# Attention scores on 32-row tiles, with the causal mask added in VectorE's row minimum

**Profiler page.** One profiled execution on the slowest core, in us unless ns is written; L12 is line 12 of the kernel. 1 busy time (PEld: TensorE's weight loads), 2 busy tenths in 40 slices (PEclk: granted clock), 3 DMA queues, 4 the chain that ended last, 5 costly groups with the idle time before them and its releaser, 6 DMA issues. The chain is left out here.

```text
span 917.2 us, 22100 instructions
## 1 busy us (share of the span) xinstructions
PE 791.1 (86%) x6384; PEld 495.0 (54%) x6384; DVE 561.6 (61%) x1388; ACT 420.3 (46%) x1086; POOL 398.6 (43%) x405
## 2 busy tenths in 40 slices
PE   4889999999778969999992699999698969999992
PEld 4556666665544644444461577767564544444462
DVE  3355454555458447878827476676659447877835
ACT  2344444444231137777740355445232137777740
POOL 1023232232222347777720366556412347777730
PEclk9999999999989989999997899999969989999997
DMA  8500000000012919999104000000013919999106
GB/s 313 207 1 1 1 0 0 0 0 1 1 46 69 360 56 322 392 392 378 45 3 183 0 2 0 1 0 0 1 46 96 353 37 323 383 390 383 49 3 229
DMA packets 52929, 116.18 MB, mean 127 GB/s; under 512 B 9740, under 2 KB 14794, under 8 KB 52320
## 3 DMA queue, kind: packets, MB, share of 16 engines
q1 hardware_dynamic: 43808, 98.18, 29.1%
q0 software_dynamic: 9024, 16.82, 5.3%
HBM read 107.33 MB, written 15.47 MB: 134 GB/s over the span
## 5 line engine op out<-in xcount | busy, mean ns | idle before, releaser
L690 POOL TENSOR_TENSOR prob<-prob,rinv 128x512 f32<-128x512 f32 (+1 forms) x128 | 105.3, 826 | 188.8 <-DVE rinv L834 188.3
L1355 POOL DMA_INDIRECT y_rows<-y,dest x94 | 104.2, 1108 | 72.5 <-ACT y L1523 51.8
L1408 PE MATMUL banks<-w,xgT 128*32 x376 | 128.6, 465 | 2.6 <-DVE lane L1566 2.1
L1413 PE MATMUL banks<-lane,xgT 128*32 128x352 f32 x1128 | 130.1, 465 | 0.0
L630 ACT ACTIVATE prob<-S,nmax 128x128 f32<-128x128 f32 (+1 forms) x256 | 104.9, 418 | 53.1 <-DVE nmax L828 52.4
L459 PE MATMUL S<-kT,qT 128*128 (+2 forms) x512 | 120.0, 344 | 6.1 <-ACT qT L609 4.5
L958 POOL DMA_INDIRECT xg<-xn_rows,ids x94 | 107.2, 1140 | 40.3 <-issue 24.7
L1566 DVE COPY lane<-w 128x704 f32 x188 | 95.0, 545 | 20.0 <-issue 17.0
L843 DVE COPY probT<-T 128x512 f32<-128x512 f32 (+1 forms) x128 | 70.3, 550 | 47.0 <-PE T L479 46.6
L1444 PE MATMUL banks<-lane,hTs 128*32 128x256 f32 x1128 | 97.4, 380 | 0.0
L1439 PE MATMUL banks<-w,hTs 128*32 x376 | 96.2, 379 | 0.0
(11 more groups left out here) (188 smaller groups left out, 1430.4 us busy)
## 6 DMA issues: line engine op xcount, KB each, us to landing
w<-w_dram SPq DMA_DIRECT2D x120, 352.0 KB
w<-w_dram SPq DMA_DIRECT2D x120, 256.0 KB
w<-y_rows SPq DMA_DIRECT2D x16, 512.0 KB, 7.4
w_wq_nopeT<-wq_nopeT_dram SPq DMA_DIRECT2D x1, 2048.0 KB, 9.6
w_wo_a<-wo_a_dram SPq DMA_DIRECT2D x1, 2048.0 KB, 16.2
xn_rows<-xn SPq DMA_DIRECT2D x2, 1024.0 KB, 4.4
w_se_up<-se_up_dram SPq DMA_DIRECT2D x1, 1536.0 KB, 18.7
xg<-xn_rows,ids POOLq DMA_INDIRECT x94
```

The source lines that it names most:

```text
L690: pool.tensor_tensor(prob[:, p % 4, :, 0:w], prob[:, p % 4, :, 0:w], rinv[:, i, 2 * p:2 * p + 2].unsqueeze(2).broadcast_to([P, 2, w]), ALU ...
L1355: pool.indirect_dma_start(g["y_dram"], bass.IndirectOffsetOnAxis(ap=dest[:, k:k + 1].bitcast(U32), axis=0), y[:, k % YD, :], None, bounds_ ...
L1408: pe.matmul(G[p % 2][0:SLOT, s, 0:2 * INTER], xgT[:, p % 2, s, c, 0:SLOT], w13[:, bass.ds(at[k], 1), c, :].rearrange("p a n -> p (a n)"), ...
L1413: last = pe.matmul(G[p % 2][rows, s, 0:2 * INTER], xgT[:, p % 2, s, c, rows], lane13[:, k % LANE_DEPTH, lane - 1, c, :], start=(c == 0), s ...
```

**Timings so far.**

| | before |
|---|---|
| device time, median of 3 runs | 921.14 us (917.48 to 922.47) |
| profiled execution, its time | 919.07 us |
| profiled execution, its span | 917.2 us |
| TensorE matmul / weight load busy | 791.1 / 495.0 us |
| VectorE / ScalarE / GpSimd busy | 561.6 / 420.3 / 398.6 us |
| first attention's pairs, from the span's start | about 45 to 208 us |
| second attention's pairs | about 518 to 653 us |
| GpSimd's spreading in the second (L699) | 32.1 us, 31 operations |
| granted TensorE clock in both stretches | 1.00 |

**Computes.**

```python
B, S, _ = hidden_states.shape
def proj(W):
    y = jnp.einsum('bsh,oh->bso', hidden_states, W)
    return y.reshape(B, S, NH, HD).transpose(0, 2, 1, 3)     # NH = 16, HD = 16
q, k, v = (proj(Wq), proj(Wk), proj(Wv))
q = q * cos + rotate_half(q) * sin
k = k * cos + rotate_half(k) * sin
scores = jnp.einsum('bhqd,bhkd->bhqk', q, k) / math.sqrt(HD)
causal = jnp.triu(jnp.ones((S, S), bool), k=1)
scores = jnp.where(causal, -jnp.inf, scores)
attn = jax.nn.softmax(scores, axis=-1)
out = jnp.einsum('bhqk,bhkd->bhqd', attn, v)
out = out.transpose(0, 2, 1, 3).reshape(B, S, H)
return jnp.einsum('bsh,oh->bso', out, Wo)
```

**Change tried.**

- Both attentions: no mask matmul. VectorE does, for each head, one tensor_tensor_reduce: -(score + mask), written to the probabilities' buffer in SBUF, and the row minimum of it beside it. ScalarE takes the exponential from that buffer with scale -1. The score banks are free once VectorE is done.
- Both: the loop over sequences is unrolled.
- Second attention: the 128 query rows are four groups of 32 (two heads each). ScalarE copies the queries twice, with the other head's 16 rows multiplied by zero. A score is a product over 32 rows on a 32-row tile of the array; two pairs are issued together, alternating between two row groups. They are issued after the transposes of pairs 1, 4, 5 and 7.

```diff
-    SPREAD_AT = [3, 5, 6, 7]
+    ROWS = 2 * HD
+    AHEAD = {1: (0, 6), 4: (1, 0), 5: (1, 2), 7: (1, 4)}
...
-            with eng.Fori(0, BATCH - 1) as b:
+            for b in range(BATCH):
                 slot(b, 0, True)
-                slot(b, 1, True)
-            slot(BATCH - 1, 0, True)
-            slot(BATCH - 1, 1, False)
+                slot(b, 1, b + 1 < BATCH)
...
                 def scores(b, i, p):
-                    if not (isinstance(b, int) and b == i == 0 and p < 4):
-                        pe.wait_ge(exp_done, pair(b, i, p) - 4)
-                    if not latent and p % 2 == 0:
-                        pe.wait_ge(spread, 4 * (2 * b + i) + p // 2 + 1)
+                    if pair(b, i, p) > 4:
+                        pe.wait_ge(max_done, pair(b, i, p) - 4)
                     w = (i + 1) * P
                     for j in range(2):
                         h = 2 * p + j
-                        to = S[p % 4][:, j * 256:j * 256 + w]
-                        pe.matmul(to, qT[:, i, h, :], k_slice(b, i, h // 8), start=True, stop=True)
-                        last = pe.matmul(S[p % 4][:, j * 256 + i * P:j * 256 + w], g["mask"][:, 0, :],
-                                         g["mask"][:, 1, :], start=False, stop=True, skip_group_check=True)
+                        last = pe.matmul(S[p % 4][:, j * 256:j * 256 + w], qT[:, i, h, :], k_slice(b, i, h // 8),
+                                         start=True, stop=True)
                     last.then_inc(scored, 1)
+                def scores_abreast(b, i, p):
+                    for q in (p, p + 1):
+                        if pair(b, i, q) > 4:
+                            pe.wait_ge(max_done, pair(b, i, q) - 4)
+                    w = (i + 1) * P
+                    for j in range(2):
+                        for q in (p, p + 1):
+                            rows = slice(ROWS * (q % 4), ROWS * (q % 4 + 1))
+                            last = pe.matmul(S[q % 4][:, j * 256:j * 256 + w], qT[rows, i, 2 * j + q // 4, :],
+                                             kT[rows, q // 4, b * SEQ:b * SEQ + w], start=True, stop=True,
+                                             tile_position=(ROWS * (q % 4), 0))
+                            if j == 1:
+                                last.then_inc(scored, 1)
...
                             turn_probs(b, i, p, nxt)
-                            if p < PAIRS - 4:
+                            if not latent:
+                                if p in AHEAD:
+                                    following, q = AHEAD[p]
+                                    if not following:
+                                        scores_abreast(b, i, q)
+                                    elif nxt:
+                                        next_scores(b, i, q, nxt)
+                            elif p < PAIRS - 4:
                                 scores(b, i, p + 4)
...
                         act.wait_ge(turned, use.written)
-                        act.activation(qc[:, :, :], T[use.bank][:, 0:2 * P].rearrange("p (k n) -> p k n", k=2),
-                                       ACT.Copy).then_inc(t_read[use.bank], 1)
+                        for j in range(2):
+                            last = act.activation(qT[:, side, 2 * j:2 * j + 2, :],
+                                                  T[use.bank][:, 0:2 * P].rearrange("p (k n) -> p k n", k=2),
+                                                  ACT.Copy, scale=g["own_side"][:, j:j + 1])
+                        last.then_inc(t_read[use.bank], 1)
...
-                        last = act.activation(prob[:, p % 4, j, 0:w], S[p % 4][:, j * 256:j * 256 + w], ACT.Exp,
-                                              bias=nmax[:, i, h:h + 1], scale=1.0, accum_out=rsum[:, i, h:h + 1])
+                        last = act.activation(prob[:, p % 4, j, 0:w], prob[:, p % 4, j, 0:w], ACT.Exp,
+                                              bias=nmax[:, i, h:h + 1], scale=-1.0, accum_out=rsum[:, i, h:h + 1])
...
-                pool.wait_ge(loaded["own_head"], 16 * len(LATE))
-                    for k in range(4):
-                        spread_queries(None, 0, k, True)
...
                 def maxima(b, i, p):
                     dve.wait_ge(scored, pair(b, i, p))
-                    dve.tensor_reduce(nmax[:, i, 2 * p:2 * p + 2],
-                                      S[p % 4][:, :].rearrange("p (j n) -> p j n", j=2)[:, :, 0:(i + 1) * P],
-                                      AX, ALU.max, negate=True).then_inc(max_done, 1)
+                    w = (i + 1) * P
+                    for j in range(2):
+                        h = 2 * p + j
+                        last = dve.tensor_tensor_reduce(prob[:, p % 4, j, 0:w], S[p % 4][:, j * 256:j * 256 + w],
+                                                        g["mask"][:, 2 * P - w:2 * P], -1.0, 3e38, ALU.add, ALU.min,
+                                                        accum_out=nmax[:, i, h:h + 1])
+                    last.then_inc(max_done, 1)
```

More of the change, by code:

```diff
@@ L62, in build @@
         g["ident"] = sb("ident", [P, P])
-        g["mask"] = sb("mask", [P, 2, P], BF16)
+        g["mask"] = sb("mask", [P, 2 * P])
         g["halves"] = sb("halves", [P, NT])
@@ L87, in _ @@
                 sp.dma_start(g["ident"][:, :], a["ident"]).then_inc(g["loaded_x"], 16)
-                sp.dma_start(g["mask"][:, :, :], a["mask"]).then_inc(g["loaded_x"], 16)
+                sp.dma_start(g["mask"][:, :], a["mask"]).then_inc(g["loaded_x"], 16)
                 sp.wait_ge(g["loaded_x"], 48)
@@ L113 @@
 LOADS = ["wkv_a", "rope_k", "wkT", "wq_nopeT", "kv_w", "rope_q", "wq_rope", "wvT", "wo_a", "gate", "se_up", "se_down",
-         "count", "own_head", "w_rot", "rope_b", "wo_b"]
-LATE = {"gate", "se_up", "se_down", "count", "own_head", "w_rot", "rope_b", "wo_b"}
+         "count", "own_side", "w_rot", "rope_b", "wo_b"]
+LATE = {"gate", "se_up", "se_down", "count", "own_side", "w_rot", "rope_b", "wo_b"}
 LATENT_ONLY = {"wkv_a", "rope_k", "wkT", "wq_nopeT", "kv_w", "rope_q", "wq_rope", "wvT", "wo_a"}
@@ L262, in attention @@
         xs = sb("xs", [P, 2, DC, P])
-        qT = sb("qT", [P, 2, HEADS, P])
+        qT = sb("qT", [P, 2, HEADS if latent else 4, P])
         rot1 = sb("rot1", [P, 2, 8 * ROPE])
@@ L288, in attention @@
             qk = sb("qk", [P, 2, D])
-            qc = sb("qc", [P, 2, P])
             kT = sb("kT", [P, 2, TOK])
@@ L300, in attention @@
         q_ready = sem("q_ready")
-        spread = sem("spread")
         vals_ready = sem("vals_ready")
@@ L457, in scores @@
                         h = 2 * p + j
-                        to = S[p % 4][:, j * 256:j * 256 + w]
-                        pe.matmul(to, qT[:, i, h, :], k_slice(b, i, h // 8), start=True, stop=True)
-                        last = pe.matmul(S[p % 4][:, j * 256 + i * P:j * 256 + w], g["mask"][:, 0, :],
-                                         g["mask"][:, 1, :], start=False, stop=True, skip_group_check=True)
+                        last = pe.matmul(S[p % 4][:, j * 256:j * 256 + w], qT[:, i, h, :], k_slice(b, i, h // 8),
+                                         start=True, stop=True)
                     last.then_inc(scored, 1)
+                def scores_abreast(b, i, p):
[11 more added lines that the diff above has]
+                                last.then_inc(scored, 1)
                 def next_scores(b, i, p, nxt):
-                    for key in ({0: [("T", 0)], 2: [("T", 1)]} if latent else {0: [KEYS]}).get(p, []):
+                    for key in ({0: [("T", 0)], 2: [("T", 1)]} if latent else {0: [("T", 0), KEYS]}).get(p, []):
                         use = Use("T", b, i, key, nxt)
                         pe.wait_ge(t_read[use.bank], use.before + 1)
-                    scores(*after(b, i), p)
+                    (scores if latent else scores_abreast)(*after(b, i), p)
                 def turn_probs(b, i, p, nxt):
@@ L522, in head @@
                     turn_probs(b, i, 0, True)
-                    scores(b, i, 4)
+                    if latent:
+                        scores(b, i, 4)
                 def slot(b, i, nxt):
@@ L553, in _ @@
                     pe.wait_ge(t_read[k], len(T_FRONT[k::2]))
-                for p in range(4):
-                    scores(0, 0, p)
+                if latent:
+                    for p in range(4):
+                        scores(0, 0, p)
+                else:
+                    for p in (0, 2, 4):
+                        scores_abreast(0, 0, p)
                 head(0, 0)
@@ L561, in _ @@
                 act.sem_inc(o_done, START)
+                if not latent:
+                    act.wait_ge(loaded["own_side"], 16 * len(LATE))
                 norm.scalar(act, g, [T[0], T[1], S[0], S[1]], xnT_done)
@@ L600, in copy_front @@
                         use = Use("T", b, i, step, nxt)
-                        if b is not None:
-                            act.wait_ge(spread, 4 * (2 * b + i + 1))
```

(17 more changed lines are left out.)

**Forecast.** TensorE was taken to set the pace in both attentions, until VectorE becomes the limit. From 921 us, 9 (first attention), 13 (second attention) and 3 (unrolling) come off, giving 896 us, range 882 to 913.

**After the run.** New time over old: 0.9862, so faster.

The changed kernel takes 905.56 us (median of 4 runs, 902.46 to 910.1) against 919.31 us (4 runs, 910.32 to 922.47) for the kernel before: ratio 0.9862, 95% interval 0.9815 to 0.991. That is 1.4% faster, inside the stated range and in the stated direction, but 9.6 us above the stated 896.

A forecast was written before the change was run, and what follows sets the result against it.

The forecast's parts named there:

- The first attention: 9 us forecast: First attention: only the mask matmuls leave TensorE, 0.06 to 0.09 us for each of 128, 8 to 11 us.
- TensorE's relief in the second attention: Second attention: masks gone and scores of two heads overlapping take 20 us off TensorE, to about 106 us.
- VectorE's added work: Second attention: two masked operations replace one reduce, 0.15 to 0.3 us for each of 64 pairs, 10 to 19 us.
- The strongest case against: Accumulator reads at 201 ns add over 35 us to VectorE in the second attention; total about 928 us; slower, chance 0.05.
- The second attention as a whole: Second attention: with TensorE and VectorE both near 110 us, the stage falls from 135 to about 122 us.
- a chain between them that is never hidden fully: Second attention: dependence between TensorE and VectorE, both near 110 us, expected to leave the stage at about 122 us.
- the first forecast step: Both attentions: TensorE sets the pace, so what leaves it counts, until VectorE, which gets work, becomes the limit.
- GpSimd's spreading off the path: Second attention: GpSimd loses the spreading, which was said to take no time from the path.
- Unrolling: 3 us forecast: Both attentions: unrolling removes loop branches and register waits, about 3 us over both.

**Why the prediction was right in direction and 10 us too low.**

**The main cause of the measured outcome.** The kernel became 1.4% faster (ratio 0.9862, 0.9815 to 0.991) because the mask matmuls left TensorE, which sets the pace in both attentions. The kernel before with its loop unrolled and only the mask moved into VectorE's row minimum took 0.989 of the time (0.986 to 0.9921): its first attention fell from 209.2 to 201.4 us, as with the whole change, and its second from 157.4 to 151.4. That move also frees the score banks earlier. This is not what gained: the time in which TensorE was not busy did not fall, it rose, from 15.6 to 17.9 us in the first attention and from 18.8 to 23.8 in the second. The 32-row tiles took about as much TensorE time away as forecast, but most of it turned into waiting. Take a steady sequence of the second attention, two slots (query tiles), from one sequence's first projection to the next one's. There the change cut TensorE's busy time by 5.50 us, from 33.39 to 27.89, and raised its waits by 3.71, from 1.83 to 5.54; only 1.79 us were left. Unrolling and the mask brought 1.22 of these 1.79 (2.50 off the busy time), the tiles with their order of issue 0.57 (3.00 off it).

The forecast added up to 25 us, 9 in the first attention, 13 in the second and 3 from unrolling; 13.8 came. The direction was right for the reason given, that what leaves TensorE counts. The time lies inside the stated range, 882 to 913 us, because the range was wide enough for a gain of half that size.

**The first attention: 9 us forecast, 7.8 us measured.** The argument was TensorE's busy share there, 155.4 of 163 us, and 0.06 to 0.09 us for each of 128 masks. TensorE's busy time in the stage fell by 10.2 us (193.64 to 183.44), 0.08 for each mask, as forecast. The stage fell by less, from 209.2 to 201.4 us, because the waits rose by 2.4; unrolling alone gave 0.5 of the 7.8.

**TensorE's relief in the second attention: 20 us forecast, 18.4 us measured** in one profile (138.65 to 120.21 busy) and 21.0 in a second of the same kernel (117.61). Four wide heads were to take 1.2 us in place of 2.05; they take 1.06. This step held, and so did its reason, that two heads overlap on different row groups: the passes start in pairs 0.01 us apart. They do so even when the matmuls of one row group are issued together and then those of the other, and four wide heads then take 1.07 us.

**VectorE's added work: 10 to 19 us forecast, 3.2 us measured** (103.07 to 106.27 busy in the stage). The single durations were right: 418 ns wide, and 84 ns for the accumulator read. But they were added as if they followed one another in full. They overlap. In the timeline a wide pair's two operations and reads start at 565.77 and the reciprocal behind them at 566.49, so the pair costs 0.72 us from start to start:

```profile
565.77 0.42 DVE L832 CUSTOM_DVE_ANT_0 prob<-S,mask 128x256 f32<-128x256 f32 x1
...
566.12 0.08 DVE L832 DVE_READ_ACCUMULATOR2_ANT nmax<- 128x1 f32 x1
566.12 0.42 DVE L832 CUSTOM_DVE_ANT_0 prob<-S,mask 128x256 f32<-128x256 f32 x1
...
566.46 0.08 DVE L832 DVE_READ_ACCUMULATOR2_ANT nmax<- 128x1 f32 x1
566.49 0.17 DVE L839 RECIPROCAL rinv<-rsum 128x2 f32<-128x2 f32 x1
```

The one reduce before, counted the same way, cost 0.61 us, so a wide pair costs 0.11 us more and not 0.15 to 0.3:

```profile
573.27 0.69 DVE L828 TENSOR_REDUCE nmax<-S 128x2 f32<-128x512 f32 x1 [0.25 <-PE S L460]
573.88 0.15 DVE L834 RECIPROCAL rinv<-rsum 128x2 f32<-128x2 f32 x1
```

So VectorE, busy 25.5 of 33.4 us in a sequence, did not become the second limit. The strongest case against, 928 us if each accumulator read costs ScalarE's 201 ns, fell with the 84 ns. Its sum was off as well: 94.5 us of VectorE's time and 35 more make 130 us, less than the stretch of 135, and not the stated 140.

**The second attention as a whole: 13 us forecast, 4.9 us measured in one profile and 7.2 in another of the same kernel.** This is the step that failed. The forecast held TensorE at 106 us and VectorE at 105 to 114, saw a stage of 122 us of the 135, and named "a chain between them that is never hidden fully" without pricing it. It looked at how much each engine does and not at what is left on TensorE's queue, which runs in the order of the program, to cover each wait. The 3.71 us of added waits in a sequence are these:

- For the rotation, 1.82 us. The second projection needs the bank of the first, which VectorE must read out. Its start stays tied to the first one's, 3.57 to 3.60 us behind it before and 3.71 after; what TensorE does between them comes free, and what is moved out leaves a hole. The change moved the score matmuls that used to stand between the projections ahead of both, so the wait went from 0.17 and 0.81 us in the two slots of a sequence to 1.29 and 1.51: from 0.98 to 2.80 us a sequence. With these scores put back between the projections it is 0.23 and 0.87; 0.56 us then come back as a wait ahead of the first projection, and the sequence is 1.05 us shorter (32.38 for 33.43). The place of these scores alone is therefore worth about 4 us over four sequences, an estimate from that difference. The stage took 147.0 us in place of 150.2 to 152.5.
- For the queries, 0.97 us. ScalarE now makes two copies with the spreading in them (0.83 us together) before the transpose bank is free, and the next transposes wait for it 1.58 us a sequence, against 0.61 before.
- For VectorE's copies of the turned probabilities, 0.66 us (0.25 to 0.91), and for ScalarE's copy ahead of the output projection, 0.23 us, which was not there before.

Not all of it comes from the tiles and their order: with only unrolling and the mask moved the waits are 3.11 us, 1.50 of them for the rotation, though the order of issue was the old one. Only the order of issue was tested by a run. No run took the other waits away; their shares are read from the traces.

One reading of this was tested and fell: that the second attention had gone over to the chain through VectorE, ScalarE and GpSimd, with slack on TensorE. With every score matmul issued twice, TensorE's busy time in a sequence rose by 4.99 us and its length by 4.42. TensorE time added at the scores still counts for 89%. That agrees with the first forecast step, that what leaves TensorE counts. That the saved time counted less because the same edit took cover away from the waits is shown for the order of issue and argued for the rest.

The forecast also had GpSimd's spreading off the path. In the steady sequence before, TensorE has no wait for it; only in the first slot it waited 1.62 us for GpSimd, where it now waits 0.77 us for ScalarE.

**A cost that was not thought of: the clock at the stage's begin.** In all five profiles of kernels with 32-row scores the granted clock fell to half in the second slot of the stage, and this slot's first projection, four matmuls, took 3.35 to 3.78 us, where the later ones take 1.96 to 1.98 at full clock. In the three profiles of kernels without them (before; unrolled; unrolled with the mask moved) it took 1.88 to 1.94 us. In the changed kernel's first profile the clock was 0.50 from 518 to 524 us. Why it fell stays open: TensorE was busy for 0.92 of the 2 us before it, but in the kernel before it was busy for only 0.53 us of the same stretch and kept 1.00. This one projection costs 1.4 to 1.8 us more at half clock, an estimate from these durations; no run removed it. From the stage's first transpose to the third slot's first projection the change therefore saved only 0.5 us (35.0 to 34.5), where unrolling and mask alone saved 2.2.

Which of 4.9 and 7.2 us one sees is chance. The two profiles of the changed kernel have the same steady sequences, 33.44 us. They differ by 1.0 us at the begin, where the first slot's first projection took 3.11 us in one and 1.88 in the other (2.93 before the change), and by 1.3 us behind the last full sequence, where the granted clock of the stage's last 8 us was 0.71 and 0.98.

**Unrolling: 3 us forecast, 1.3 us in the stages measured,** and a ratio of 0.9996 (0.9957 to 1.0035), which is no difference that can be measured.

What stays open: the kernel with the scores back between the projections had a shorter second attention, but took 904.03 us in all against 905.3 to 905.6. The first expert stage, with the same code in all kernels, took from 251.4 to 256.9 us in the eight profiles, so single gains of 3 to 5 us are hard to see in the whole.

**What to carry to other kernels.**

Price a saving on an engine that works its queue in order slot by slot: list each wait of the slot and what stands behind it in the queue, and ask whether the saved work, or a new place of it, was the cover of one. Put work that is ready between two operations that share a buffer, not ahead of both. The busy time that leaves an engine was not the gain in either stage here: 10.2 us gave 7.8 in the first attention, and 5.50 us gave 1.79 in a sequence of the second. And count an operation by the distance to the next start and not by its duration: VectorE's operations of 0.42 us here overlapped their successors by 0.07.

**What the runs showed of the hardware.**

- Score matmuls on 32 rows cost 1.06 us for eight passes of 256 columns (0.13 us a pass), against 0.86 us for four passes on 128 rows (0.22). The passes of the two row groups start in pairs, 0.01 us apart, and the last pairs follow each other in 0.22 us, the step of 128 rows: a pass is no cheaper, two run at a time. The Trainium skill, "TensorE: Matmul & The Clock Gate", section "Why this matters for your kernels", has it that a matmul with 32 rows alone takes as long as one with 128 and that the gain lies in tiles that run at the same time. The traces agree; no run here had one row group only.
- The order of issue made no difference: with the four passes of one row group issued ahead of the four of the other, the passes still start in pairs (1.06 and 1.07 us, sequences of 33.43 and 33.48 us).
- A tensor_tensor_reduce with an accumulator output shows as two instructions on VectorE, 418 and 84 ns at 128x256, and a pair of them takes 0.72 us from first start to the next operation, where one tensor_reduce of 128x512 took 0.61.
- Exponentials from SBUF with the mask added took 501 ns at 128x256, from PSUM before 469 ns.
- The Trainium skill, "TensorEngine Tiling (Array Packing)", section "PSUM Bottleneck", warns that tiling speeds up TensorE and not the engines that empty PSUM. The traces agree so far that, from the kernel with only the mask moved to the whole change, TensorE's time for a sequence fell from 30.89 to 27.89 us and VectorE's only from 25.68 to 25.48. VectorE did not become the limit: 3.71 of TensorE's 5.54 us of waits were for single VectorE operations, with VectorE busy 25.5 of 33.4 us.
